# First batch's scores in strips, row terms spread by TensorE, and one chunk in the last expert turn

## Chip, cores and metric

The kernel runs on one core of one Trainium2 chip. The metric is the device time of one execution in microseconds. The time before is the median of three executions, 1789.89 us (1788.31 to 1790.67).

## What is computed

One layer of graph attention and then one layer of experts, over 8 batches of 2048 nodes with 256 features, all in float32:

```python
h = layernorm(x) @ W                                   # (8, 2048, 256)
s1, s2 = h @ a[:256], h @ a[256:]
e = leaky_relu(s1[:, :, None] + s2[:, None, :], 0.2)
attention = softmax(where(adj > 0, e, -9e15), axis=-1)
x = x + elu(attention @ h)
f = layernorm(x)
p = softmax(relu(f @ router_w1 + router_b1) @ router_w2 + router_b2)
top_w, top_i = top_k(p, 2); r = softmax(top_w)
y_e = relu(relu(f @ w1[e] + b1[e]) @ w2[e] + b2[e]) @ w3[e] + b3[e]   # 6 experts
x = x + sum over the two chosen experts of r * y_e
```

## The kernel before

Every engine runs a program written out by hand; the order on an engine is the order of its code, and semaphores join the engines (`wait_ge(sem, value)` ahead of an instruction, `.then_inc(sem, 1)` behind it).

**Attention stage** (`attend_stage`). A half `G` is 1024 nodes (16 halves, two for each batch), a step `(G, s)` is one of 16 blocks of 128 neighbours. In step n the vector engine makes `q` (`weigh`, L1029) out of the row terms `r_row`, the column terms `bent` and the adjacency bytes. ScalarE rounds it to `p_hi` (`to_hi`, L819), the vector engine makes the remainder `p_lo` (`to_lo`, L1036), and TensorE adds the products into four PSUM banks `acc` with 12 matmuls of 512 columns (`step`, L635). In the first batch each step also turns one of 32 pieces of the adjacency matrix into bytes (`convert`, L1017). A piece is a 512 KB load into one of four slots (`load_adj`, L413), and load p waits until convert p-4 is done. Four converts (`EARLY = 4`) stand ahead of the loop over steps, and step n holds convert n+4.

**Prologue, first batch.** TensorE takes the mean of W (L730) and the vector engine centres W into `wc` and `wac`. TensorE then makes two scores for each token (L699), with 128 tokens as the stationary operand and 2 columns moving, 16 tiles of 128 tokens. For later batches it does so in strips (`strip_scores`, L708): `wac` padded to 32 columns is stationary, 64 tokens move in each of four column strips, ScalarE copies the bank (`copy_scores`, L836), and `turn_scores` (L718) puts the tokens back on partitions. Then come small operations on 16 columns up to `r_col`, the row terms with a token on each partition. They are needed along the free axis on all partitions: TensorE transposes `r_col` (L724), the vector engine copies it to `rT` (`row_copy`, L1101), SyncE's queue saves it to memory (`save_rows`, L432) and loads it back repeated over all partitions (`load_rows`, L428). Meanwhile `token_stats` (L1048) and `token_moments` (L1052) give the layer norm's terms, ScalarE takes their root (`std1`) and scales the tokens (`scale_group`, L848), and `group_hi` (L855) and `group_lo` (L1105) split them for TensorE.

**Expert stage** (`expert_stage`). Tokens were scattered into a list for each expert. A list is cut into chunks of 512 tokens, and a turn takes `PAIR = 2` chunks, h = 0 and 1. `TURNS` is 35, from 64 full chunks and at most 5 more of rounding: 69 chunks in 70 places, so that place 69 (turn 34, h = 1) is idle whatever the routing is, with its list rows and output rows in padding. In a turn TensorE does layers 0 and 1 for both chunks (L1778) and then the last (L1791), ScalarE evicts with two relus (L1826, L1828), the vector engine makes remainders (L1900), and ScalarE and the vector engine finish `y` (L1840, L1914). GpSimd then adds `y` to the output with one indirect DMA for each 128 tokens (L1743), four for a chunk. Ahead of a chunk's first add it waits on `added[0]` and `added[1]` for the values in `adds_i`. Inside a list nothing new is asked; where a list begins, and for every idle chunk, all adds issued so far must have landed:

```python
dve.scalar_tensor_tensor(starts_part, owners, float(PARTS), starts_part, ALU.is_ge, ALU.max)
```

## Time and profile before

| | before |
|---|---|
| median of 3 executions | 1789.89 us |
| profiled execution, its own time | 1789.84 us |
| its span, first to last instruction | 1788.0 us |
| TensorE, VectorE, ScalarE, GpSimd busy | 93%, 87%, 71%, 45% |

The span is shorter than the time by 1.84 us. Busy shares are means over two stages and a prologue. In the prologue and in the tail no engine is close to its share, so those two places are read instruction by instruction.

### The profile page before, as it was taken

Reading aid. Unit: us, or ns where it says so; the run is one execution under the profiler, and the core shown is the slowest. Engines: PE = TensorE matmul, PEld = TensorE weight load, DVE = VectorE, ACT = ScalarE, POOL = GpSimd, SP = SyncE. Lnnn points to the kernel's source line nnn. Section 1 sums busy time; section 2 is a strip of 40 time slices with the busy share of each in tenths; the row PEclk is TensorE's granted clock in tenths of the full one; section 3 lists DMA queues with packets and bytes.
Section 4 is the critical chain, followed back from the end, with each engine's and each line's share of the span. In section 5 each row is a group of like instructions: output and inputs, shape, how many; then the busy total and the mean of one; then the engine's idle time right before and its main releaser. Section 6 shows DMA issues by size and latency. Waiting matters only on the chain. (4 is left out here: it accounts for less than half of the span.)

```text
span 1788.0 us, 32074 instructions
## 1 busy us (share of the span) xinstructions
PE 1663.1 (93%) x9332; PEld 1369.2 (77%) x9333; DVE 1547.1 (87%) x3584; ACT 1264.4 (71%) x2105; POOL 799.8 (45%) x581
## 2 busy tenths in 40 slices
PE   3899999999999999999999947899999999999994
PEld 3687777877877877877778826788888888888883
DVE  5999989989989889899899786788888888888883
ACT  3458668577776876686686635777887887887883
POOL 1000004413521441342244256777767766676775
PEclk9999999999999999999999977999999999999997
DMA  7743324435244344334233266566665665665654
GB/s 245 248 150 103 118 72 154 134 115 164 87 136 137 100 143 145 102 128 142 95 107 107 86 224 208 113 111 103 125 105 100 124 107 100 124 108 95 127 82 50
DMA packets 149454, 224.63 MB, mean 126 GB/s; under 512 B 14448, under 2 KB 117488, under 8 KB 149104
## 3 DMA queue, kind: packets, MB, share of 16 engines
q1 hardware_dynamic: 96656, 152.64, 26.6%
q0 software_dynamic: 52704, 70.83, 22.6%
q8 instruction: 48, 0.79, 0.2%
q14 instruction: 46, 0.38, 0.1%
HBM read 131.53 MB, written 91.87 MB: 125 GB/s over the span
## 5 line engine op out<-in xcount | busy, mean ns | idle before, releaser
L635 PE MATMUL acc<-arena 128*128 128x512 f32 x3072 | 774.9, 404 | 30.4 <-DVE arena L1036 28.2
L635 PEld LDWEIGHTS acc<-arena 128*128 128x128 f32 x3072 | 571.2, 189 | 173.1 <-DVE arena L1036 28.1
L1743 POOL DMA_INDIRECT out<-bytes,token x280 | 465.3, 1662 | 199.7 <-issue 107.5
L575 POOL DMA_INDIRECT lists<-xrow,pos x224 | 286.3, 1278 | 547.3 <-DVE xrow L1253 483.0
L819 ACT ACTIVATE arena<-q,faint 128x1024 fp32r<-128x1024 f32 x256 | 294.1, 1149 | 125.6 <-DVE q L1029 124.2
L1029 DVE SCALAR_TENSOR_TENSOR q<-r_row,bent,bytes 128x1024 f32<-128x1024 f32 x256 | 326.1, 1274 | 2.5 <-DMA r_row<-row_terms 2.2
L1036 DVE SCALAR_TENSOR_TENSOR arena<-q,faint,arena 128x1024 fp32r<-128x1024 f32 x256 | 326.7, 1276 | 0.0
L1826 ACT ACTIVATE relu<-ps_a,bias 128x512 f32<-128x512 f32 x280 | 193.4, 691 | 71.4 <-DVE bias L1867 39.1
L1900 DVE TENSOR_TENSOR a_lo<-relu,a_hi 128x512 fp32r<-128x512 f32 x280 | 192.5, 688 | 38.0 <-ACT a_hi L1828 29.9
L1828 ACT ACTIVATE a_hi<-ps_a,bias 128x512 fp32r<-128x512 f32 x280 | 191.9, 685 | 0.0
L1791 PE MATMUL ps_y<-arena,a_hi 128*128 x1120 | 182.1, 284 | 0.0
L1840 ACT ACTIVATE bytes<-ps_y,weight 128x256 f32<-128x256 f32 x280 | 117.7, 472 | 52.1 <-PE ps_y L1791 50.3
L1791 PEld LDWEIGHTS ps_y<-arena,a_hi 128*128 128x128 f32 x1120 | 150.7, 188 | 0.2
L648 PE MATMUL z<-wc,U 128*128 128x258 f32 x496 | 127.8, 379 | 0.0
L1914 DVE SCALAR_TENSOR_TENSOR bytes<-b_cur,weight,bytes 128x256 f32<-128x256 f32 x280 | 119.7, 479 | 5.9 <-ACT bytes L1840 1.7
L1890 DVE TENSOR_TENSOR x_lo<-ps_x,x_hi 128x512 fp32r<-128x512 f32 x140 | 90.0, 685 | 32.1 <-ACT x_hi L1815 32.1
L1791 PE MATMUL ps_y<-arena,a_lo 128*128 x560 | 110.7, 279 | 0.0
L648 PEld LDWEIGHTS z<-wc,U 128*128 128x128 f32 x496 | 93.5, 189 | 16.7
L1815 ACT ACTIVATE x_hi<-ps_x 128x512 fp32r<-128x512 f32 x140 | 76.1, 600 | 40.3 <-PE ps_x L1760 40.3
L1760 PE MATMUL ps_x<-ident,bytes 128*128 128x128 f32 x560 | 76.3, 280 | 29.1 <-DMA bytes<-lists 19.3
L873 ACT ACTIVATE e<-z,rden 128x256 f32<-128x256 f32 x120 | 56.8, 473 | 62.4 <-DVE rden L1111 61.8
L568 POOL PARTITION_ALL_REDUCE peak<-top x8 | 6.6, 830 | 208.9 <-DVE top L1075 208.7
(243 smaller groups left out, 2473.2 us busy)
## 6 DMA issues: line engine op xcount, KB each, us to landing
bytes<-lists SPq DMA_DIRECT2D x70, 520.0 KB, 4.9
xbuf<-x SPq DMA_DIRECT2D x56, 512.0 KB, 4.1
xres<-x SPq DMA_DIRECT2D x32, 512.0 KB, 5.1
xrow<-adjT SPq DMA_DIRECT2D x32, 512.0 KB, 5.3
out<-xres SPq DMA_DIRECT2D x32, 512.0 KB, 3.1
xT_tok<-xT SPq DMA_DIRECT2D x56, 256.0 KB, 3.6
r_row<-row_terms SPq DMA_DIRECT2D x16, 512.0 KB, 4.4
out<-bytes,token POOLq DMA_INDIRECT x280, 3.9
```

The source lines that it names most:

```text
L575: pool.indirect_dma_start(A["lists"], bass.IndirectOffsetOnAxis(ap=pos_of(g)[:, u, k:k + 1].bitcast(U32), axis=0), rows_of(n)[:, u % QUAD, ...
L635: done = pe.matmul(acc[a][:, :], gs[:, s, cols], ps[:, n % PRING, ins], start=(s == 0 and i == 0), stop=(s == SLOTS - 1 and i == 2), skip_ ...
L648: done = pe.matmul(z_of(n)[:, 0:PW], U[:, k, tile * P:(tile + 1) * P], wc[:, k, :], start=(k == 0), stop=(k == KF - 1))
L819: act.activation(p_hi[:, n % PRING, :], q[:, n % QRING, :], ACT.Identity, bias=faint[:, g // BH % 2, s:s + 1]).then_inc(hi_ready, 1)
L1029: dve.scalar_tensor_tensor(q[:, n % QRING, :], r_row[:, ih, :], bent[:, b % 2, s:s + 1], t.adj[:, s, ih * HALF:(ih + 1) * HALF], ALU.max, ...
L1036: dve.scalar_tensor_tensor(p_lo[:, n % PRING, :], q[:, n % QRING, :], faint[:, g // BH % 2, s:s + 1], p_hi[:, n % PRING, :].bitcast(F32), ...
L1743: pool.indirect_dma_start(A["out"], bass.IndirectOffsetOnAxis(ap=token[:, s, h, u:u + 1].bitcast(U32), axis=0), y[:, s, h, u, :], None, bo ...
L1791: last = pe.matmul(ps_y[u // 2][:, u % 2, :], a, w, start=(i == 0 and u % 2 == 0), stop=(i == len(products) - 1), skip_group_check=True)
L1826: act.activation(relu[:, i % 2, :], ps_a[h][m][:, :], ACT.Relu, bias=bias[:, s, h, l, m:m + 1]).then_inc(relu_ready, 1)
L1828: act.activation(a_hi[h][:, m, :], ps_a[h][m][:, :], ACT.Relu, bias=bias[:, s, h, l, m:m + 1]).then_inc(ahi_ready, 1)
L1900: dve.tensor_tensor(a_lo[h][:, m, :], relu[:, i % 2, :], a_hi[h][:, m, :].bitcast(F32), ALU.subtract).then_inc(alo_ready, 1)
L1914: dve.scalar_tensor_tensor(y[:, s, h, u, :], b3_cur[:, s, h, :], weight[:, s, h, u:u + 1], y[:, s, h, u, :], ALU.mult, ALU.add).then_inc(y ...
```

## The change

Three parts.

1. The first batch's scores are made with `strip_scores`, `copy_scores` and `turn_scores` like those of later batches. The transposed tokens `xT0` and `xT1` come in chunks of 256 tokens. `wac` and `wc` are centred ahead of the token statistics.
2. The row terms of the first half (1024 of them) no longer go through memory. `spread_rows` repeats a column of `r_col` as stationary operand against the identity, eight times, into two of the banks `acc`, and the vector engine copies these to `r_row` (128x512 twice). The second half still goes through memory. The order of the prologue changes on every engine: eight converts stand ahead of the loop in place of four, four of them ahead of `score_copy`; `to_lo(0)` moves out of the loop; `scale_group(0, 2)` moves into it; on SyncE's queue six adjacency loads now come ahead of `save_rows`.
3. In the last turn (`alone`) only chunk 68 is done. Its 512 tokens are split into two blocks of 256 that take the places of h = 0 and 1, and GpSimd issues four adds in place of eight.

```diff
-        EARLY = 4
+        EARLY = 2 * STAGES
...
+            for p in range(STAGES, 2 * STAGES + 2):
+                load_adj(p)
             save_rows(0)
-            load_rows(0, 0)
-            for p in range(STAGES, STAGES + EARLY):
+            load_rows(0, 1)
+            for p in range(2 * STAGES + 2, STAGES + EARLY):
                 load_adj(p)
-            load_rows(0, 1)
...
+            def spread_rows():
+
+                pe.wait_ge(cols_ready, C_ROW)
+                for tile in range(HT):
+                    done = pe.matmul(acc[tile // QUAD][:, tile % QUAD * P:(tile % QUAD + 1) * P],
+                                     r_col[:, tile:tile + 1].to_broadcast([P, P]), t.ident[:, :], start=(tile % QUAD == 0),
+                                     stop=True, skip_group_check=True)
+                done.then_inc(rows_spread, 1)
...
-            for tile in range(HT):
-                done = scores(lambda k: xT0[:, k, tile * P:(tile + 1) * P], tile, tile == 0)
-                if tile % 2:
-                    done.then_inc(s_ready, 1)
...
+            for half, (arrived, source) in enumerate(((xT0_in, xT0), (xT1_in, xT1))):
+                pe.wait_ge(arrived, 16)
+                for c in range(BT // 4):
+                    strip_scores(source[:, c, :, :], half * (BT // 4) + c)
             pe.wait_ge(ident_ready, 1)
+            turn_scores(0)
             pe.wait_ge(norm, N_RAW)
+            spread_rows()
             turn_rows_terms(0)
...
+            copy_scores(0)
             columns(0)
             row_terms(0)
             scale_group(0, 0)
             group_hi(0, 0)
+            to_hi(0)
             scale_group(0, 1)
             group_hi(0, 1)
-            to_hi(0)
-            scale_group(0, 2)
...
+        def alone(c):
+
+            return isinstance(c, int) and c == TURNS - 1
+
+        def block_of(c, h):
+
+            if not alone(c):
+                return h, slice(0, CHUNK), slice(0, CHUNK)
+            return 0, slice(h * CHUNK // PAIR, (h + 1) * CHUNK // PAIR), slice(0, CHUNK // PAIR)
...
             def turn(c, s):
-                for h in range(PAIR):
+                for h in range(1 if alone(c) else PAIR):
                     before = [pool.value_load(t.adds_i[0:1, i, bass.ds(c * PAIR + h, 1)], min_val=1,
...
-            pool.wait_ge(added[0], (TURNS + 1) // 2 * TU * 16)
+            pool.wait_ge(added[0], ((TURNS + 1) // 2 * TU - CU) * 16)
             pool.wait_ge(added[1], TURNS // 2 * TU * 16)
```

The vector engine's order from the first batch's row bound to the first steps is the part of the prologue on which the most rests. `bytes<-xrow` is a convert, `q<-r_row` is `weigh`, `arena<-q` is `to_lo`, `arena<-xbuf` is `group_lo`. Before:

```order
L1101 COPY rT<-X 16x128 [waits r_turned]
L1017 TENSOR_SCALAR bytes<-xrow 128x1024 [waits adj_in1]
L1017 TENSOR_SCALAR bytes<-xrow 128x1024 [waits adj_in2]
L1017 TENSOR_SCALAR bytes<-xrow 128x1024 [waits adj_in3]
L1105 TENSOR_TENSOR arena<-xbuf,arena 128x1024 [waits ghi_ready]
L1029 SCALAR_TENSOR_TENSOR q<-r_row,bent,bytes 128x1024 [waits adj_ready,cols_ready,r_in0]
L1029 SCALAR_TENSOR_TENSOR q<-r_row,bent,bytes 128x1024 [waits adj_ready]
L1105 TENSOR_TENSOR arena<-xbuf,arena 128x1024 [waits ghi_ready]
L1017 TENSOR_SCALAR bytes<-xrow 128x1024 [waits adj_in0,small_in,const_zero]
L1029 SCALAR_TENSOR_TENSOR q<-r_row,bent,bytes 128x1024 [waits adj_ready]
L1036 SCALAR_TENSOR_TENSOR arena<-q,faint,arena 128x1024 [waits hi_ready]
```

And the same stretch of the changed kernel:

```order
L1305 COPY r_row<-acc 128x512 [waits rows_spread]
L1305 COPY r_row<-acc 128x512
L1038 SCALAR_TENSOR_TENSOR q<-r_row,bent,bytes 128x1024 [waits adj_ready,cols_ready,rows_copied]
L1111 TENSOR_TENSOR arena<-xbuf,arena 128x1024 [waits ghi_ready]
L1045 SCALAR_TENSOR_TENSOR arena<-q,faint,arena 128x1024 [waits hi_ready]
L1038 SCALAR_TENSOR_TENSOR q<-r_row,bent,bytes 128x1024 [waits adj_ready]
L1107 COPY rT<-X 16x128 [waits r_turned]
L1023 TENSOR_SCALAR bytes<-xrow 128x1024 [waits adj_in2]
L1023 TENSOR_SCALAR bytes<-xrow 128x1024 [waits adj_in3]
L1111 TENSOR_TENSOR arena<-xbuf,arena 128x1024 [waits ghi_ready]
L1023 TENSOR_SCALAR bytes<-xrow 128x1024 [waits adj_in0,small_in,const_zero]
L1038 SCALAR_TENSOR_TENSOR q<-r_row,bent,bytes 128x1024 [waits adj_ready]
```

The copy to `rT` moved from ahead of the first `weigh` to behind the second, and the first `to_lo` moved ahead of the second `weigh`.

SyncE's queue issues all loads and stores of the stage. `xrow<-adjT` is an adjacency piece, `row_terms<-rT` is `save_rows`, `r_row<-row_terms` is `load_rows`. Before, from the store of the zeros on:

```order
L452 DMA out<-e 128x4x256 [waits zero_ready]
L432 DMA row_terms<-rT 16x128 [waits norm]
L428 DMA r_row<-row_terms 128x1024 [waits r_saved]
L413 DMA xrow<-adjT 128x1024 [waits adj_ready] x4
L428 DMA r_row<-row_terms 128x1024 [waits r_saved]
L413 DMA xrow<-adjT 128x1024 [waits adj_ready]
L419 DMA xT_tok<-xT 128x512 [waits s_ready] x2
```

And in the changed kernel:

```order
L454 DMA out<-e 128x4x256 [waits zero_ready]
L415 DMA xrow<-adjT 128x1024 [waits adj_ready] x6
L434 DMA row_terms<-rT 16x128 [waits norm]
L430 DMA r_row<-row_terms 128x1024 [waits r_saved]
L415 DMA xrow<-adjT 128x1024 [waits adj_ready] x3
L421 DMA xT_tok<-xT 128x512 [waits s_ready] x2
```

Pieces 4 to 9 moved ahead of the save, and pieces 10, 11 and 12 stand behind the save and the load that waits for it.

GpSimd's program behind its loop of turns, before (`adds_i` is the table of values to wait for):

```order
L1735 TENSOR_LOAD adds_i
L1735 ISA x2
L1743 DMA out<-bytes,token 16896x256 [waits added1,token_ready,added0,y_ready]
L1743 DMA out<-bytes,token 16896x256 [waits y_ready] x3
L1735 TENSOR_LOAD adds_i
L1735 ISA x2
L1735 TENSOR_LOAD adds_i
L1735 ISA x2
L1743 DMA out<-bytes,token 16896x256 [waits added1,token_ready,added0,y_ready]
L1743 DMA out<-bytes,token 16896x256 [waits y_ready] x3
L1606 UNCONDITIONAL_BRANCH [waits added1,added0]
```

And in the changed kernel:

```order
L1764 TENSOR_LOAD adds_i
L1764 ISA x2
L1764 TENSOR_LOAD adds_i
L1764 ISA x2
L1772 DMA out<-bytes,token 16896x256 [waits added1,token_ready,added0,y_ready]
L1772 DMA out<-bytes,token 16896x256 [waits y_ready] x3
L1619 UNCONDITIONAL_BRANCH [waits added1,added0]
```

The second group of four adds and the wait ahead of it are gone.

## Rows read from the trace of the kernel before

**Rows 1.** Timeline of GpSimd's adds: start us, length us, instruction, [idle before <-what ended it].

```profile
1760.37 1.54 POOL L1743 DMA_INDIRECT out<-bytes,token  x1 [0.31 <-issue]
1765.21 1.54 POOL L1743 DMA_INDIRECT out<-bytes,token  x1 [3.30 <-DVE bytes L1914]
...
1770.77 1.55 POOL L1743 DMA_INDIRECT out<-bytes,token  x1 [0.30 <-issue]
1775.25 1.54 POOL L1743 DMA_INDIRECT out<-bytes,token  x1 [2.92 <-issue]
...
1780.79 1.54 POOL L1743 DMA_INDIRECT out<-bytes,token  x1 [0.30 <-issue]
```

**Rows 2.** Chain that ended last, in order of time, tail: start us, length us, what.

```profile
1774.41 0.02 POOLq L86
```

**Rows 3.** Timeline of the last turn, ScalarE and VectorE.

```profile
1748.34 0.69 ACT L1826 ACTIVATE relu<-ps_a,bias 128x512 f32<-128x512 f32 x1 [0.94 <-DVE bias L1867]
...
1759.02 0.84 ACT L1840 ACTIVATE bytes<-ps_y,weight 128x256 f32<-128x256 f32 x2 [0.20 <-issue]
...
1763.91 0.88 DVE L1914 SCALAR_TENSOR_TENSOR bytes<-b_cur,weight,bytes 128x256 f32<-128x256 f32 x2 [0.47 <-ACT bytes L1840]
```

**Rows 4.** Timeline of the prologue, from the scores to the first row terms.

```profile
13.17 6.99 PE L699 MATMUL X<-wac,U 128*128 128x2 f32 x32 [3.43 <-DVE wac L1277]
...
21.49 0.31 ACT L926 ACTIVATE std<-mv,eps 128x16 f32<-128x16 f32 x1
...
27.02 0.19 DVE L1062 COPY raw_s<-X 128x32 f32<-128x32 f32 x1 [6.90 <-PE X L699]
...
29.53 0.22 ACT L832 ACTIVATE r_col<-row 128x16 f32<-128x16 f32 x1 [0.20 <-DVE row L1084]
...
30.44 0.27 DVE L1101 COPY rT<-X 16x128 f32<-16x128 f32 x1
...
32.96 0.33 SPq L428 DMA_DIRECT2D r_row<-row_terms  x1
```

**Rows 5.** Timeline of the prologue, the first steps.

```profile
37.20 2.48 DVE L1029 SCALAR_TENSOR_TENSOR q<-r_row,bent,bytes 128x1024 f32<-128x1024 f32 x2 [2.22 <-DMA r_row<-row_terms]
38.52 1.15 ACT L819 ACTIVATE arena<-q,faint 128x1024 fp32r<-128x1024 f32 x1 [1.74 <-DVE q L1029]
39.59 1.22 DVE L1105 TENSOR_TENSOR arena<-xbuf,arena 128x1024 fp32r<-128x1024 f32 x1
...
44.06 18.21 PE L635 MATMUL acc<-arena 128*128 128x512 f32 x67 [13.80 <-DVE arena L1036]
...
46.72 0.69 DVE L1017 TENSOR_SCALAR bytes<-xrow 128x1024 uint8<-128x1024 int32 x1
```

**Rows 6.** DMA view of 33.2 to 33.6: issue, count, KB, us to landing.

```profile
xrow<-adjT SPq DMA_DIRECT2D x1, 512.0 KB, 6.0
```

**Rows 7.** Timeline, a later batch's scores: one chunk's strips, a step, the copy.

```profile
78.44 0.43 PE L708 MATMUL X<-xT_tok,wac 128*32 128x64 f32 x16 [3.08 <-DMA xT_tok<-xT]
...
79.44 3.01 PE L635 MATMUL acc<-arena 128*128 128x512 f32 x12
...
83.11 0.60 ACT L836 ACTIVATE packed<-X 128x512 f32<-128x512 f32 x1 [3.96 <-PE X L708]
```

**Rows 8.** The page: a vector operation on 512 elements that reads PSUM.

```profile
L1890 DVE TENSOR_TENSOR x_lo<-ps_x,x_hi 128x512 fp32r<-128x512 f32 x140 | 90.0, 685 | 32.1 <-ACT x_hi L1815 32.1
```

**Rows 9.** Windows, step matmuls alone: stretch, us, PE and PEld busy (count), clock, DMA.

```profile
44.00:49.00 5.00, 4.94 (x12) 3.95 (x13) 1.00 0.86 302
```

**Rows 10.** Timeline of the first batch's second half, TensorE and VectorE.

```profile
117.11 5.81 PE L635 MATMUL acc<-arena 128*128 128x512 f32 x24
...
132.69 0.27 PE L724 MATMUL X<-ident,r_col 128*16 128x128 f32 x1
...
133.00 0.28 DVE L1101 COPY rT<-X 16x128 f32<-16x128 f32 x1
...
141.70 3.04 PE L635 MATMUL acc<-arena 128*128 128x512 f32 x12 [1.22 <-DVE arena L1036]
```

More of the change, by code:

```diff
@@ L695, in count_ranks, with strip_scores @@
                 done.then_inc(rank_ready, 1)
-            def scores(source, tile, first):
-                for k in range(KF):
-                    done = pe.matmul(first_scores[:, tile, :], source(k), wac[:, k, 0:2], start=(first and k == 0),
-                                     stop=(k == KF - 1), skip_group_check=True)
-                return done
-            def strip_scores(b, c):
-                pe.wait_ge(xT_in[c % 2], ((b - 1) * 4 + c // 2 + 1) * 16)
+            def strip_scores(source, c):
                 for k in range(KF):
@@ L1283, in _ @@
                 token_moments(0, tile)
+            for p in range(STAGES):
+                convert(p)
             score_copy(0)
@@ L1289, in _ @@
             row_bounded(0)
-            convert(0)
             token_scale(0)
```

128 lines of the change are left out of this document (71 added, 57 removed).

## Prediction

> **What bounds the kernel now.** I read the page first, then the chain that ended last, then the timelines of the prologue and of the tail, because the change touches nothing between them. The profile's page has TensorE at 93% and VectorE at 87%, as the table above says. Over the middle a microsecond is therefore worth something only if it moves both engines, and a shift made in the prologue is carried to the end, since the waits in between are on other engines or on a load issued a little before. The ends are different. In the tail GpSimd alone sets the end: its adds start 1.85 us apart inside a chunk, with gaps ahead of the last two chunks [rows 1]. Ahead of place 69 the last add of chunk 68 started at 1770.77, the queue moves on at 1774.41 [rows 2], and the next add starts at 1775.25: 3.64 us to land and 0.84 to restart. That is the wait of an idle chunk for all adds so far. In the prologue TensorE's first step waits for `to_lo`, which stands behind the row terms' way through memory and the scores [rows 4, 5].
>
> **The tail.** Before, eight adds run from 1765.21 on, and the last starts at 1780.79; what follows it takes 1788.0 - 1780.79 = 7.2 us. Now there are four, and the last starts where the fourth did, at 1770.77. The end comes 1780.79 - 1770.77 = 10.0 us earlier. This holds if chunk 68's first add still starts at 1765.21. Its row names VectorE as releaser, but that is the last `y` of place 69 (1763.91 + 0.88), which this chunk does not need. The gap from 1760.37 to 1765.21 is 4.84, close to the 4.48 of the next one, so it is the landing of chunk 67's last add. The new last turn must have its `y` by then. ScalarE starts the turn at 1748.34 and does 16 relus of 256 columns at 0.42 (0.84 for two, [rows 3]), 6.7 us, then four copies at 0.42 with the last layer in between; even with 3 us more for the hand-overs `y` is done by about 1760, 5 us early. Halving the blocks is thus worth nothing by itself and costs nothing. **-10.0 us**, bounds -9.6 and -10.4 from the two gap lengths.
>
> **The prologue, up to the row terms.** ScalarE's root of the variances ends at 21.80 and is tied to loaded tokens and VectorE's moments, which keep their place. The new scores come earlier than that. One chunk in strips takes 0.43 at TensorE's full rate [rows 7]. At this place it runs at the lower one: in the first 5 us of steps there are 12 matmuls of 512 columns, 0.42 each [rows 9], against 0.24 later (5.81 for 24, [rows 10]); the granted clock in that row says 1.00 all the same, so here I go by the pace, which is that of 1.2 GHz. Eight chunks at 0.86 are 6.9 us, and from 13.17, where the scores begin at the latest, they end by 20.1. The scores are off the path, and ScalarE's place in the order is the new limit: `packed` is copied from 21.8 to 22.4 (0.60, [rows 7]). The turn is eight weight loads of 128 columns. At this clock one costs 6.99 / 32 = 0.22 [rows 4], together 1.75, and 0.4 for the first load and the end: `score_copy` starts at 24.6 in place of 27.02, **-2.4**. The four converts ahead of it (4 x 0.69) stand in VectorE's idle time of 6.90 ahead of 27.02 [rows 4], end before 24.6, and are hidden by the same wait. The chain of small operations stays, so `r_col` is ready at 29.75 - 2.4 = 27.3.
>
> **Spreading the row terms.** 16 matmul instructions (eight, two each in float32). No row has this form. Below it lies the 0.22 of a weight load when the 128 columns move under the next load, above it twice that, 0.44, when they do not; it is nearest to the row of [rows 4], where both overlap. 16 x 0.22 = 3.5, and 0.4 for start and end: 31.2. The other bound gives 34.7. Then two copies of 512 elements out of PSUM. A convert of 1024 elements SBUF to SBUF takes 0.69 [rows 5], by which a copy would be 0.35; the operation on 512 elements that reads PSUM takes 0.685 [rows 8]. I take 1.3 for both, against 0.7 at the other end. `weigh(0)` starts at 32.5 in place of 37.20, **-4.7**.
> The Trainium skill (VectorE: DVE Perf Modes, Why PSUM operands drop a tier) has float32 with a PSUM operand at the single rate, which speaks for the higher price; by the lower one the sum would be 0.6 us better.
>
> **From there to the steps.** `to_hi(0)` follows 1.3 behind and takes 1.15, `group_lo` fills that time, and `to_lo(0)` runs 35.0 to 36.3. TensorE's first step starts near 36.5 in place of 44.06. That looks like -7.5 but is not the shift, because VectorE then owes work that it had done before. An operation on 1024 elements starts about 1.2 before the next and a convert 0.6, as each overlaps the next by 0.09 (39.59 against 37.20 + 2.48, [rows 5]). In its order: `weigh(1)` 1.2, `rT` at 37.4 (0.25), two converts 1.2, `group_lo` 1.15, convert, weigh, convert, weigh 3.6, `to_lo(1)` 1.2. It asks for convert 10 at 44.8; the matching place before is 46.72 [rows 5]. **-1.9** if the piece is there.
> It is not. Piece 10 stands on SyncE's queue behind `save_rows`, which waits for the copy to `rT`, now late. Before, the `rT` copy started at 30.44, the load of rows was issued at 32.96 for 0.33 and the piece behind it at 33.3, landing after 6.0 [rows 4, 6]: 8.9 us from copy to landing. From 37.4 that is 46.3; with fewer loads behind it perhaps 45.4. I take 45.9, a stall of 1.1. What is late next is everything of VectorE's: the shift in the first half is 45.9 - 46.72 = **-0.8**. VectorE goes without a break from 39.59 on, and TensorE follows.
>
> **Four converts fewer in the loop.** Steps 24 to 27 lose one each, 0.6 a piece, 2.4 in all. Until 132.69 TensorE is bound by its own work, 24 matmuls in 5.81 and then a projection, with no idle time ahead of either, and VectorE's copy to `rT` at 133.00 waits for TensorE's transposition at 132.69 + 0.27 [rows 10]. So three of the four are lost against that wait. The fourth stands behind it, where TensorE waits for VectorE (1.22 at 141.70): **-0.6**.
>
> Sum: -10.0 - 0.8 - 0.6 = -11.4. The profiled execution was 1789.84, and the median of the runs 1789.89 is the same: **1778.4 us**.
>
> **Rivals.**
> *The prologue gives all it has.* The piece lands in time (-1.9) and all four converts count (-2.4): -14.3, 1775.5 us. For it: loads issued alone land sooner than the 6.0. Against it: the `rT` row at 133.00 that starts right as TensorE ends.
> *The prologue costs.* Spreading takes 0.44 an instruction, `weigh(0)` starts at 36.0, `rT` at 40.9, the piece lands 49.4, which is 2.7 behind before; with -0.6 and -10.0: -7.9, 1781.9 us. The forecast and this one differ in one row, the length of the 16 matmuls.
> *TensorE stays at 1.2 GHz (the slower side).* The first step now runs alone from 36.5 to 41.6 at the lower clock, and then TensorE waits for `to_lo(1)` until about 45. If the clock does not rise behind such gaps through the first batch, a step costs 12 x 0.43 = 5.1 in place of 3.1 (half of 5.81, and a share of a projection). Six such steps eat the 11.4 us; all of the first half would give 1789.84 - 11.4 + 16 x 2.0 = 1810. Against it: behind an idle time of 3.08 at 78.44 twelve matmuls took 3.01 [rows 7], and the first steps ran at the lower pace before, too [rows 9], so that a slow step or two is already in the time.
> By the Trainium skill (TensorE: Matmul & The Clock Gate, Why this matters for your kernels) an idle gap between bursts puts the engine back to the lower clock; the row at 79.44 does not show it for its gap, and this gap is longer.
> *The last chunk does not shrink the tail*, because the adds of 68 start later: it would need `y` later than 1765, and there are 5 us to spare. Were they late by half a chunk, 5 us, the time would be 1783.4; it has part of the 0.03 below for what is unseen.
>
> **How the numbers follow.** Forecast 0.65, all of the prologue 0.15, costly prologue 0.14, clock 0.03, something unseen 0.03. The forecast's own range is 1777.0 to 1779.8. For 8 in 10 the range reaches into both neighbours, 1775.4 to 1781.8. About 0.2% (3.6 us) is what a measurement of this kernel can tell from no change. The first three cases are all past it, 0.94; within it 0.03, slower 0.03.
>
> **What would show it.** Tail: 276 adds in place of 280, the last about 7.2 us ahead of the end, `y` done before GpSimd's gap. Prologue: `raw_s` near 24.6 with ScalarE's copy right behind the root; 16 matmuls in about 3.5 us; `weigh(0)` near 32.5; TensorE's first step near 36.5 and then idle; a VectorE wait on `xrow` ahead of its eleventh convert; a VectorE wait on `r_turned` near 132. The prediction is wrong if the last add of chunk 67 does not move by the prologue's shift, or if piece 10 lands later than 47.

## Result and the profile after

| | before | after |
|---|---|---|
| median of the runs on one chip | 1790.28 us (4 runs, 1788.31 to 1792.85) | 1774.60 us (4 runs, 1773.69 to 1776.06) |
| profiled execution, its own time | 1789.84 us | 1774.01 us |
| its span | 1788.0 us | 1772.2 us |

The ratio is 0.9917, 95% interval 0.9905 to 0.9929: 14.9 us faster (12.7 to 17.0). The forecast was 11.4 us faster, 1778.4, with a range of 1775.4 to 1781.8. The median of 1774.60 lies 0.8 below that range. The ratio, put on the prediction's base of 1789.89, gives 1775.0 with an interval of 1772.9 to 1777.2, which reaches into it. So the way and the mechanism were forecast, and the size was met only at the edge. In the experiments below one execution of the changed kernel, of 2087.09 us at a granted clock of 0.75, is left out of its median and ratio. The shares of the engines are the same as before (TensorE 93%, VectorE 87%). As before, the middle tells little and the two ends are read row by row.

**The tail.** GpSimd's timeline after, from the last add of chunk 67 on (start, length, instruction, [idle before <-what ended it]); it answers to [rows 1]:

```profile
1754.85 1.54 POOL L1772 DMA_INDIRECT out<-bytes,token  x1 [0.30 <-issue]
1759.58 1.54 POOL L1772 DMA_INDIRECT out<-bytes,token  x1 [3.19 <-issue]
...
1765.14 1.55 POOL L1772 DMA_INDIRECT out<-bytes,token  x1 [0.30 <-issue]
```

The gap ahead of chunk 68 has stayed (1759.58 - 1754.85 = 4.73, before 4.84), the gap ahead of place 69 is gone with its four adds. From the last add of chunk 67 to the last add of all it is 10.29 us, before 1780.79 - 1760.37 = 20.42. What follows the last add takes 7.06 (before 7.21). Together, 10.13 and 0.15, that is -10.3 us in the tail. ScalarE and VectorE are done long before, as these rows of the last turn show (they answer to [rows 3]):

```profile
1743.48 0.47 ACT L1858 ACTIVATE relu<-ps_a,bias 128x256 f32<-128x256 f32 x1 [0.94 <-DVE bias L1900]
...
1752.13 0.84 ACT L1873 ACTIVATE bytes<-ps_y,weight 128x256 f32<-128x256 f32 x2 [0.68 <-PE ps_y L1822]
```

```profile
1752.64 0.88 DVE L1949 SCALAR_TENSOR_TENSOR bytes<-b_cur,weight,bytes 128x256 f32<-128x256 f32 x2 [0.57 <-ACT bytes L1873]
```

The last `y` ends at 1753.5, 6 us ahead of the add at 1759.58.

**The prologue.** TensorE's timeline after, to set beside [rows 4, 5]:

```profile
11.45 1.94 PE L706 MATMUL X<-U,wac 128*32 128x64 f32 x64 [0.98 <-DVE wc L1281]
15.82 1.94 PE L706 MATMUL X<-xbuf,wac 128*32 128x64 f32 x64 [2.44 <-DMA xbuf<-xT]
23.32 1.84 PE L716 MATMUL z<-ident,packed 128*128 128x8 f32 x8 [5.56 <-ACT packed L840]
28.07 3.75 PE L724 MATMUL acc<-ident,r_col 128*128 128x128 f32 x16 [2.91 <-ACT r_col L836]
...
37.18 5.46 PE L640 MATMUL acc<-arena 128*128 128x512 f32 x12 [5.14 <-DVE arena L1045]
45.54 4.59 PE L640 MATMUL acc<-arena 128*128 128x512 f32 x12 [2.90 <-DVE arena L1045]
```

VectorE's timeline after, beside [rows 4, 5]:

```profile
17.31 2.90 DVE L1057 BATCH_NORM_STATS2 stats<-xres 128x6 f32<-128x256 f32 x8 [2.76 <-DMA xres<-x]
...
25.20 0.19 DVE L1068 COPY raw_s<-z 128x32 f32<-128x32 f32 x1
...
31.86 1.29 DVE L1305 COPY r_row<-acc 128x512 f32<-128x512 f32 x2 [1.99 <-PE acc L724]
33.19 1.28 DVE L1038 SCALAR_TENSOR_TENSOR q<-r_row,bent,bytes 128x1024 f32<-128x1024 f32 x1
...
38.09 0.27 DVE L1107 COPY rT<-X 16x128 f32<-16x128 f32 x1
...
46.48 0.69 DVE L1023 TENSOR_SCALAR bytes<-xrow 128x1024 uint8<-128x1024 int32 x1 [0.99 <-DMA xrow<-adjT]
```

The first step of TensorE starts 6.9 us sooner (37.18, before 44.06), and yet the convert at the matching place in VectorE's order, that of step 2, starts only 0.24 us sooner (46.48, before 46.72). It is piece 10 here, counted from zero, and was piece 6 before, since eight converts and not four now stand ahead of the loop. In between TensorE waits 2.90 for the next `to_lo`, and VectorE works off what it owes and then waits 0.99 for piece 10.

### The profile page after: what moved, and what is told of

It reads as the page before. It is cut to its first block and busy times, and to the rows that moved or that the text cites. A ratio compares the mean times of both kernels' runs of the same rounds, so it can differ in the third digit from the quotient of the medians.

```text
span 1772.2 us, 32173 instructions
## 1 busy us (share of the span) xinstructions
PE 1651.6 (93%) x9396; PEld 1357.3 (77%) x9397; DVE 1545.8 (87%) x3582; ACT 1259.2 (71%) x2102; POOL 793.4 (45%) x577
## 5 line engine op out<-in xcount | busy, mean ns | idle before, releaser
L1772 POOL DMA_INDIRECT out<-bytes,token x276 | 458.7, 1662 | 194.9 <-issue 105.6
L1858 ACT ACTIVATE relu<-ps_a,bias 128x512 f32<-128x512 f32 (+1 forms) x280 | 191.7, 685 | 69.9 <-DVE bias L1900 38.9
L1934 DVE TENSOR_TENSOR a_lo<-relu,a_hi 128x512 fp32r<-128x512 f32 (+1 forms) x280 | 190.3, 680 | 35.5 <-ACT a_hi L1860 28.3
L1860 ACT ACTIVATE a_hi<-ps_a,bias 128x512 fp32r<-128x512 f32 (+1 forms) x280 | 190.3, 680 | 0.0
```

Of the source, the lines that this page charges most:

```text
L1772: pool.indirect_dma_start(A["out"], bass.IndirectOffsetOnAxis(ap=token[:, s, h, u:u + 1].bitcast(U32), axis=0), y[:, s, h, u, :], None, bo ...
L1858: act.activation(relu[:, i % 2, own], ps_a[h][m][:, own], ACT.Relu, bias=bias[:, s, chunk, l, m:m + 1]).then_inc(relu_ready, 1)
L1860: act.activation(a_hi[h][:, m, own], ps_a[h][m][:, own], ACT.Relu, bias=bias[:, s, chunk, l, m:m + 1]).then_inc(ahi_ready, 1)
L1934: dve.tensor_tensor(a_lo[h][:, m, own], relu[:, i % 2, own], a_hi[h][:, m, own].bitcast(F32), ALU.subtract).then_inc(alo_ready, 1)
```

## Experiments

Each kernel was profiled once and timed in five or six executions (eleven for the prologue alone and for the kernel before again) beside the kernel before on the same chip. The kernels of one table share its executions of the kernel before. Each table is from another chip, the last one from two, and the ratios, not the medians, are what can be set side by side across them.

### One part alone, and the changed kernel again

| kernel | median | ratio to before, 95% interval |
|---|---|---|
| before (17 runs) | 1787.50 | |
| tail alone | 1776.93 | 0.9942, 0.9928 to 0.9957 |
| prologue alone | 1785.70 | 0.9990, 0.9981 to 0.9998 |
| changed, again | 1776.11 | 0.9929, 0.9916 to 0.9943 |
| changed, loads first | 1773.24 | 0.9920, 0.9907 to 0.9932 |

**Tail alone**: the kernel before with part 3 of the change.

```diff
-                for h in range(PAIR):
+                for h in range(1 if alone(c) else PAIR):
...
-            pool.wait_ge(added[0], (TURNS + 1) // 2 * TU * 16)
+            pool.wait_ge(added[0], ((TURNS + 1) // 2 * TU - CU) * 16)
```

> The kernel before with the last turn alone changed (one chunk, four adds fewer). Theory (the tail's term of the sum was right): 10.0 us faster than before, 9.5 to 10.5, ratio 0.9944, and the last adds 1.85 us apart with one gap of 4.8 ahead of chunk 68. Rival (the tail gave part of the surplus of 4 us): 12 or more.

Measured: 0.0058 of 1787.5 is 10.4 us (7.7 to 12.9). GpSimd's timeline of this kernel at the end:

```profile
1757.12 1.54 POOL L1759 DMA_INDIRECT out<-bytes,token  x1 [0.30 <-issue]
...
1767.49 1.55 POOL L1759 DMA_INDIRECT out<-bytes,token  x1 [0.30 <-issue]
```

The tail after chunk 67 is 10.37 us long to its last add, as in the changed kernel. But look at where it begins. Up to this add GpSimd's program is that of the kernel before, and the last add of chunk 67 started at 1760.37 there [rows 1], 3.25 us later. The other engines already work on the changed last turn by then; whether the edit or the execution made the difference is seen below, where the kernel before is profiled again.

**Prologue alone**: the kernel before with parts 1 and 2.

```diff
-        EARLY = 4
+        EARLY = 2 * STAGES
...
+            turn_scores(0)
             pe.wait_ge(norm, N_RAW)
+            spread_rows()
```

> The changed prologue with the last turn as before. Theory (steps as predicted, the rest luck of loads and of the clock): 1.4 us faster than before, 0.5 to 2.5. Rival (the prologue's order gives more than its shift at step 31, by something later in the program): 4 to 6 us faster, and a trace whose shift against before grows behind step 31.

Measured: 0.0010, 1.8 us (0.4 to 3.4). VectorE's timeline:

```profile
46.03 0.69 DVE L1023 TENSOR_SCALAR bytes<-xrow 128x1024 uint8<-128x1024 int32 x1 [0.84 <-DMA xrow<-adjT]
```

The convert of step 2 starts 0.69 sooner than before, behind much the same wait for piece 10 as in the changed kernel. The two parts together are 12.2 us.

**Changed, again.**

> The changed kernel again, for a second trace and a narrower interval. Theory (luck): the jumps of the first trace at the waits on transposed tokens (near 184, 433, 563, 684, 813 us) come at other places or sizes, and the gain lies between 11.4 and 15.7. Rival (fixed by the program): the same jumps within 0.3 us, and a gain of 15 to 16.

Measured: 12.7 us (10.2 to 15.0) by the ratio, against 14.9 in the first comparison, inside the range of my theory. In the traces the two executions stay within 1.0 us of each other through the whole attention stage, so most of the jumps come at the same places, though not all within the rival's 0.3. Behind it they part: the last add of chunk 67 starts at 1758.44, 3.6 later than in the first trace of the same program (1754.85).

**Loads first**: pieces 10 and 11 are loaded ahead of the save of the row terms.

```diff
-            for p in range(STAGES, 2 * STAGES + 2):
+            for p in range(STAGES, STAGES + EARLY):
                 load_adj(p)
             save_rows(0)
             load_rows(0, 1)
-            for p in range(2 * STAGES + 2, STAGES + EARLY):
-                load_adj(p)
```

> The changed kernel with adjacency pieces 10 and 11 loaded ahead of the save of the row terms. Theory (piece 10 is late because it stands behind the save): the wait of 0.99 on it ahead of the eleventh convert is gone, to_lo(2) starts 1.0 earlier, and the time is 0.5 to 1.0 us under the changed kernel. Rival (VectorE's stall hides under something else): no wait there, but the same time.

Measured: 1773.24. VectorE's timeline:

```profile
45.31 0.67 DVE L1021 TENSOR_SCALAR bytes<-xrow 128x1024 uint8<-128x1024 int32 x1
```

The wait is gone, and convert 10 starts 1.17 us sooner than in the changed kernel. The piece had stood behind the save, as predicted. The shift lasts: `to_lo` of step 28 starts at 138.36, in the changed kernel at 139.56. By the medians it is 2.9 us, more than the 1.0 of my theory, but the intervals of the two ratios overlap, so the rows are the better measure.

### What in the prologue is worth something, and where the rest is lost

| kernel | median | ratio to before, 95% interval |
|---|---|---|
| before (15 runs) | 1788.27 | |
| before, profiled again | 1788.13 | 1.0003, 0.9994 to 1.0012 |
| row terms by memory | 1776.54 | 0.9936, 0.9922 to 0.9950 |
| old scores | 1774.04 | 0.9923, 0.9909 to 0.9936 |
| turn earlier | 1753.29 | 0.9807, 0.9794 to 0.9820 |

**Before, profiled again**, with no edit.

> The kernel before once more, unchanged, for a second profiled execution of it. In the first one TensorE's clock fell at 576 to 579 us and steps lost 1.5 us there, and some loads of tokens came 0.5 to 1 us late. If the extra 4 us between the profiled executions of before and after are such luck, this execution has a span 2 to 4 us shorter than 1788.0 with the same prologue (weigh of step 0 at 37.2, first step at 44.1) and the same tail (7.2 us behind the last add), and its attention stage is 2 to 3 us ahead of the first one by its end. If instead the change itself earns those 4 us in the middle, the span is again within 1 us of 1788.0.

Measured: span 1785.6, 2.4 us shorter. GpSimd's timeline has the last add of chunk 67 and the last add of all at:

```profile
1757.74 1.54 POOL L1743 DMA_INDIRECT out<-bytes,token  x1 [0.31 <-issue]
...
1778.21 1.54 POOL L1743 DMA_INDIRECT out<-bytes,token  x1 [0.30 <-issue]
```

1757.74 against 1760.37 for the same program. So about 2.6 of the 5.5 us by which chunk 67 came sooner in the changed kernel (1754.85) belong to the one execution of before, not to the change. They were lost in the attention stage, as I had expected: its last `to_lo` starts at 1011.40 in the first execution and at 1008.09 in this one. With the changed kernel's own spread of 3.6 us at this add, the 2.9 that are left can't be read as the prologue's gain either.

**Row terms by memory**: the changed kernel with the first half's row terms saved and loaded again.

```diff
-            spread_rows()
...
-            for p in range(STAGES, 2 * STAGES + 2):
+            for p in range(STAGES, 2 * STAGES):
                 load_adj(p)
             save_rows(0)
+            load_rows(0, 0)
+            for p in range(2 * STAGES, 2 * STAGES + 2):
+                load_adj(p)
             load_rows(0, 1)
...
-            dve.wait_ge(rows_spread, 1)
-            for i in range(HT // QUAD):
-                dve.tensor_copy(r_row[:, 0, i * QW:(i + 1) * QW], acc[i][:, :]).then_inc(rows_copied, 1)
```

> The changed kernel, except that the first half's row terms go through memory again: no spreading matmuls, no copies out of PSUM, the copy to rT ahead of converts 5 and 6, the save and the load of rows on SyncE's queue ahead of pieces 10 to 12. My theory: the spread shortens the way to the first step but moves little, since VectorE owes the same work and piece 10 stands behind the save in the changed kernel. Here rT is copied near 28.5, the rows land near 35.0, weigh(0) starts at 35 to 35.5 in place of 33.19, group_lo fills part of the wait, and convert 10 is asked for with its piece already there, at 46.0 to 46.8 in place of 46.48. Shift of the steps 4 to 20 against the changed kernel -0.5 to +0.5 us, median 1774 to 1777. Rival: the spread is worth what it moves weigh(0) by, 2 us or more, and the median is 2 to 5 us above the changed kernel.

Measured: 1776.54, in the range of my theory, but its mechanism fell. SyncE's queue:

```profile
28.71 0.34 SPq L434 DMA_DIRECT2D row_terms<-rT  x1
32.11 0.34 SPq L430 DMA_DIRECT2D r_row<-row_terms  x1
```

VectorE's timeline:

```profile
36.36 1.28 DVE L1035 SCALAR_TENSOR_TENSOR q<-r_row,bent,bytes 128x1024 f32<-128x1024 f32 x1 [3.87 <-DMA r_row<-row_terms]
...
48.39 0.69 DVE L1023 TENSOR_SCALAR bytes<-xrow 128x1024 uint8<-128x1024 int32 x1
```

The save took 3.4 us to land among the loads of pieces and the load of rows another 4.2, and `weigh(0)` came 3.2 us later than in the changed kernel, where I had put 2.1. Convert 10 has no wait for its piece, as expected, and is still 1.91 us later; so is `to_lo` of step 28 (141.48, in the changed kernel 139.56). Spreading the row terms by TensorE is thus worth 1.9 us at the steps, with the order of loads that goes with it. The ratios point the same way (0.9936 against 0.9929 and 0.9917), but their intervals overlap, and by the times alone this can't be told from nothing.

**Old scores**: the changed kernel with the first batch's scores made tile by tile, 2 columns moving.

```diff
-            for half, (arrived, source) in enumerate(((xT0_in, xT0), (xT1_in, xT1))):
-                pe.wait_ge(arrived, 16)
-                for c in range(BT // 4):
-                    strip_scores(source[:, c, :, :], half * (BT // 4) + c)
+            pe.wait_ge(xT0_in, 16)
+            for tile in range(HT):
+                done = scores(lambda k: xT0[:, k, tile * P:(tile + 1) * P], tile, tile == 0)
...
-            turn_scores(0)
```

> The changed kernel, except that the first batch's scores are made tile by tile again, with 128 tokens stationary and 2 columns moving, without the copy to packed and the turn. My theory: the scores are off the path once W is centred ahead of the statistics, since they start near 11.5 and need 7 us for each half: 128 pairs at 0.11 end near 25.5, against 25.20 for the copy to raw_s in strips; the copy starts at 25.3 to 26.0 and the steps 4 to 20 are 0 to 0.8 us later than in the changed kernel, median 0 to 1 us above it. Rival: strips are what moves the row terms, and without them raw_s is back near 27.0 and the steps 1.8 us or more later.

Measured: 1774.04, no slower. TensorE's timeline of the scores, and VectorE's of the copy behind them:

```profile
11.12 6.99 PE L704 MATMUL X<-wac,U 128*128 128x2 f32 x32 [0.98 <-DVE wc L1294]
17.97 6.97 PE L704 MATMUL X<-wac,xbuf 128*128 128x2 f32 x32
```

```profile
24.97 0.19 DVE L1081 COPY raw_s<-X 128x32 f32<-128x32 f32 x1 [1.13 <-PE X L704]
```

The old scores take 13.8 us where the strips take 3.9, and `raw_s` is copied at 24.97 where it was 25.20: the root of the variances and the turn stand in the strips' way. What had moved the scores forward is that W is centred ahead of the statistics: these old scores start 2.05 us sooner than in the kernel before (11.12, before 13.17 [rows 4]), and the copy comes exactly 2.05 sooner (24.97, before 27.02). The strips themselves are worth nothing here, and the rival of this run fell.

**Turn earlier**: one line of the changed kernel, in TensorE's loop.

```diff
-                    if s == 9 and G % 2 == 1 and bn is not None:
+                    if s == 8 and G % 2 == 1 and bn is not None:
                         ...
                         turn_rows_terms(bn)
```

> The changed kernel with one edit: the transposition of the next half's row terms stands in TensorE's order one step sooner, at step 8 of an odd half in place of step 9. My theory: three of the four converts that left the first batch's loop were lost against VectorE's wait on r_turned near 132, because TensorE gets there late. One step sooner takes 3 us off this wait wherever it exists. In the first batch the steps from 28 on are 1.5 to 2 us earlier than in the changed kernel, and in later batches VectorE's waits on r_turned (22 us in all over six of them) shrink to under 8 us; but TensorE is bound by its own work around most of them, so the median falls by 1 to 5 us only. Rival: TensorE alone binds there, VectorE's wait is slack, and the time stays within 1 us, or TensorE itself waits for the column terms and loses up to 1 us a batch.

Measured: 1753.29, 21 to 23 us below the two medians of the changed kernel (20 to 22 by the ratios), four times what I had thought the most. The waits of VectorE (us in total, times, longest us), in the changed kernel:

```profile
DVE rT L1107 <- PE X L731: 23.6, 7, 3.7
```

In the kernel with the earlier turn this row is gone. VectorE's timeline of the first batch with the earlier turn:

```profile
129.77 1.28 DVE L1045 SCALAR_TENSOR_TENSOR arena<-q,faint,arena 128x1024 fp32r<-128x1024 f32 x1
130.97 0.27 DVE L1107 COPY rT<-X 16x128 f32<-16x128 f32 x1
```

In the changed kernel:

```profile
129.99 1.28 DVE L1045 SCALAR_TENSOR_TENSOR arena<-q,faint,arena 128x1024 fp32r<-128x1024 f32 x1
132.77 0.28 DVE L1107 COPY rT<-X 16x128 f32<-16x128 f32 x1 [1.51 <-PE X L731]
```

Up to `to_lo` at 129.8 the two differ by 0.22 us, at the copy by 1.80. The 1.6 us gained in between are, within 0.2, the three converts that I had called lost: they pay once nothing waits there. In the later batches the two kernels part by 3 us each: from one batch's copy to `rT` to the next it is 124.2 us in the mean of the changed kernel, and 121.2 with the earlier turn. Why is seen in a table by windows (busy us and count of PE, PEld, DVE, ACT, POOL, then clock, DMA share, GB/s), of the same stretch of two later batches, in the changed kernel:

```profile
226.00:282.00 56.00, 53.96 (x249) 42.45 (x248) 48.38 (x112) 42.95 (x71) 7.92 (x7) 1.00 0.30 100
350.00:406.00 56.00, 53.93 (x249) 42.44 (x248) 48.47 (x112) 42.98 (x71) 16.84 (x15) 1.00 0.36 118
```

and with the earlier turn:

```profile
224.00:277.00 53.00, 53.00 (x252) 42.74 (x250) 48.53 (x112) 43.11 (x70) 8.25 (x7) 1.00 0.31 105
345.00:398.00 53.00, 53.00 (x252) 42.74 (x250) 48.66 (x112) 43.18 (x70) 17.03 (x15) 1.00 0.37 125
```

The same work on VectorE and ScalarE stands in 53 us in place of 56, and TensorE has no idle time left. VectorE asked for the transposition while TensorE still had 12 matmuls ahead of it, lost up to 3.7 us, and TensorE then waited for the `to_lo` that came late. Each engine waited once for the other, and the profile showed only parts of it: 2.0 us a batch as TensorE's idle time (its 10.6 us of waits for `to_lo` between 170 and 1020 us are gone too). The third microsecond lies in TensorE's busy time, 53.96 against 53.00 for about as many matmuls; since the ends of matmuls are modelled, where in it isn't shown.

### Do the gains add, and what sets the first batch

| kernel | median | ratio to before, 95% interval |
|---|---|---|
| before (9 runs) | 1787.76 | |
| before with the earlier turn | 1768.62 | 0.9892, 0.9873 to 0.9911 |
| loads first and earlier turn | 1753.16 | 0.9805, 0.9790 to 0.9820 |
| converts put off | 1753.50 | 0.9804, 0.9790 to 0.9818 |
| before (9 runs, another chip) | 1790.32 | |
| converts on GpSimd | 1756.58 | 0.9809, 0.9794 to 0.9824 |

**Before with the earlier turn**: the kernel before, and nothing but that one line.

> The kernel before with nothing of the change, only the transposition of row terms at step 8 in place of step 9. Six of the seven waits of 3.2 to 3.7 us on it lie in batches 2 to 7, where the two kernels are the same, and go: 19 to 20 us. In the first batch the kernel before has hardly such a wait, since its four extra converts fill it, so there nothing is won. My theory: 1767.5 to 1769.5, and the whole change on top of it is worth 14 to 16 us (to 1753.3) where it was worth 12 to 14 before, because its converts now count in full. Rival: the gains only add, the change is worth the same 12 to 13 us, and this kernel has 1765.3 to 1766.3.

Measured: 1768.62, as expected. 19.1 us by the medians without any of the change. The change, with loads first, is worth 0.9892 - 0.9805 (the row below) = 0.0087 on top of it, 15.5 us. By the two intervals that can be anything from 11 to 20, so the times do not exclude the rival that the gains only add. The rows speak for the converts counting in full: `to_lo` of step 28 starts at 140.25 here and at 137.75 in the changed kernel with the earlier turn, 2.5 sooner, where the steps' own shift (0.43 at the third `to_lo`) and four converts at 0.6 make 2.8.

**Loads first and earlier turn**: both edits above.

> The changed kernel with both edits that helped: pieces 10 and 11 loaded ahead of the save of the row terms, and the transposition of row terms at step 8 in place of step 9. The stall on piece 10 (0.8 us at 46.26 with the earlier transposition alone) lies in a stretch where VectorE sets the pace, up to TensorE's last wait for it at 64.4 us. My theory: the two add, the steps from 4 on are 0.8 to 1.2 us earlier than with the earlier transposition alone, and the median is 1752.0 to 1752.8 where that alone had 1753.29. Rival: with TensorE bound everywhere the 0.8 is taken up by its first later wait for a load, and the time stays within 0.3 us of 1753.3.

Measured: 1753.16, the lowest median of all, 34.6 us below the kernel before beside it and 21 to 23 below the changed kernel. Against the earlier turn alone it is 0.1 us, which can't be told from nothing: the rival held. The steps from 4 on come 0.5 sooner, where my theory had 0.8 to 1.2.

**Converts put off**: the changed kernel with the earlier turn, and four converts and a `group_lo` moved off VectorE's way to `to_lo(1)`.

```diff
-        EARLY = 2 * STAGES
+        EARLY = STAGES
...
-            for p in range(STAGES + 2, EARLY):
-                convert(p)
-            group_lo(0, 1)
...
-                    if EARLY + n < PIECES:
+                    if STAGES + 2 <= EARLY + n < PIECES:
                         convert(EARLY + n)
...
                     if 0 < n < STEPS:
                         to_lo(n)
+                    if n == 1:
+                        group_lo(0, 1)
```

> The changed kernel with the earlier transposition, and with VectorE's debt of the first steps put off: converts 7 and 8 no longer stand ahead of the loop, the loop converts piece n+4 in step n from step 2 on in place of n+8, and the second group_lo stands behind to_lo(1). In the kernel with the earlier transposition alone TensorE does step 0 at 37.1 to 41.6, waits 3.9 us for to_lo(1) at 44.2, and waits once more 1.5 us at 64.4; from then on it is bound by its own work. My theory: VectorE has slack later, so four converts (2.4 us), a group_lo (1.2 us) and the stall on piece 10 (0.8 us) can leave the way to to_lo(1): it starts near 39.8, TensorE goes from step 0 to step 1 with little idle time, and of the 5.4 us of waits 3.5 to 5.0 are gained, median 1748.3 to 1749.8. Rival: the converts put off come back in steps 24 to 27 and the loads that wait for them are late, or TensorE runs longer at its lower clock, and no more than 1.5 us are left.

Measured: 1753.50, nothing won; the rival held. TensorE's timeline of this kernel, then of the earlier turn alone:

```profile
42.25 3.01 PE L638 MATMUL acc<-arena 128*128 128x512 f32 x12 [0.38 <-DVE arena L1043]
47.52 12.72 PE L638 MATMUL acc<-arena 128*128 128x512 f32 x48 [2.25 <-DVE arena L1043]
61.35 3.03 PE L638 MATMUL acc<-arena 128*128 128x512 f32 x12 [1.11 <-DVE arena L1043]
...
133.87 3.02 PE L638 MATMUL acc<-arena 128*128 128x512 f32 x12 [0.43 <-DVE arena L1043]
```

```profile
45.50 14.04 PE L640 MATMUL acc<-arena 128*128 128x512 f32 x48 [3.86 <-DVE arena L1045]
...
64.36 3.03 PE L640 MATMUL acc<-arena 128*128 128x512 f32 x12 [1.50 <-DVE arena L1045]
...
135.78 3.09 PE L640 MATMUL acc<-arena 128*128 128x512 f32 x12
```

Step 1 comes 3.25 us sooner and a step near 61 still 3.0; at 134 only 1.9 are left, and from step 28 on 0.9. I had taken TensorE's lack of waits behind 64.4 as proof that VectorE has slack there. It has none (windows of VectorE alone: busy us, clock, DMA share, GB/s):

```profile
66.00:76.00 10.00, 10.00 (x18) 0.93 0.78 269
...
126.00:136.00 10.00, 10.00 (x11) 1.00 0.38 108
```

Over the seven windows of 10 us VectorE is busy 69.89 of 70. Work put off inside the first batch is paid inside the first batch.

**Converts on GpSimd**: loads first and earlier turn, and six of the first batch's converts on the idle engine.

```diff
+            def convert(p):
+                pool.wait_ge(adj_in[p % STAGES], (p // STAGES + 1) * 16)
+                pool.tensor_scalar(t.adj[:, p % BT, p // BT * HALF:(p // BT + 1) * HALF], adj_stage[:, p % STAGES, :], 0.0,
+                                   None, ALU.is_gt).then_inc(adj_pooled, 1)
+
+            for p in by_pool[:4]:
+                convert(p)
...
-                    if EARLY + n < PIECES:
+                    if EARLY + n < PIECES and EARLY + n not in by_pool:
                         convert(EARLY + n)
```

> The changed kernel with pieces 10 and 11 loaded ahead of the save, the earlier transposition, and six of the first batch's converts (pieces 12, 16, 20, 24, 28 and 32, counted from one) on GpSimd, which has nothing else to do there. The run with the converts put off gave back in steps 24 to 27 what it had gained, with VectorE busy 69.9 of the 70 us from 66 to 136 us, so VectorE's work in sum sets the first batch's length and not its order. My theory: six converts of 0.60 us less on VectorE make the steps from 28 on 2.5 to 3.6 us earlier than in the kernel with both edits (median 1753.16), median 1749.5 to 1751, if GpSimd needs under 3 us for one and does not slow VectorE. Rival: TensorE sets the length from step 6 on, as its waits suggest, and nothing over 0.5 us is gained. Third: GpSimd and VectorE hinder each other, VectorE's operations beside a GpSimd convert take longer (1.28 us for q and arena, 0.68 for a convert alone), and the time is the same or worse, 1753 to 1757.

Measured: 1756.58 beside a before of 1790.32, a ratio of 0.9809 where it was 0.9805 without this edit: no gain. GpSimd's timeline, then VectorE's beside the first of these converts, then the same `weigh` in the kernel with loads first and earlier turn:

```profile
44.02 7.85 POOL L596 TENSOR_SCALAR bytes<-xrow 128x1024 uint8<-128x1024 int32 x1 [15.54 <-DMA xrow<-adjT]
...
111.43 2.81 POOL L596 TENSOR_SCALAR bytes<-xrow 128x1024 uint8<-128x1024 int32 x1 [8.18 <-issue]
```

```profile
49.32 1.88 DVE L1056 SCALAR_TENSOR_TENSOR q<-r_row,bent,bytes 128x1024 f32<-128x1024 f32 x1
```

```profile
50.52 1.27 DVE L1036 SCALAR_TENSOR_TENSOR q<-r_row,bent,bytes 128x1024 f32<-128x1024 f32 x1
```

A convert takes GpSimd 2.8 to 7.9 us where VectorE needs 0.68. Beside the six converts most operations of VectorE kept their length, but eight grew, by 0.1 to 0.9 us each (this one from 1.27 to 1.88). Over all that ran beside them I add up 4.2 us, against the 3.6 that six converts save. `to_lo` of step 20 is no further ahead of the kernel without this edit than that of step 0 was (0.8 us both). The third theory held.

## Why the prediction was right

**The tail** was forecast at -10.0 with bounds -9.6 and -10.4. The traces have -10.3 and the kernel with the tail alone 10.4. Both reasons held: `y` was done 6 us early, and the gap ahead of chunk 68 is the landing of chunk 67's last add, not VectorE's work, since it kept its length (4.73) when that work was gone.

**The row terms.** `raw_s` at 25.20 for 24.6. The 0.6 is late data: the last statistics waited for their tokens until 17.31, before until 16.42, and the root of the variances ended at 22.70 in place of 21.80. The spread took 3.75 us for 16 instructions, 0.21 from one to the next, which is the lower bound (0.22), so the costly-prologue rival fell by the row that was named for it. The copies took 1.29 for 1.3. `weigh(0)` started at 33.19 for 32.5, `to_lo(0)` at 35.69 for 35.0, TensorE's first step at 37.18 for 36.5: each late by the same 0.6 to 0.7.

**The stall on piece 10** was forecast at 1.1 and is 0.99 in the changed kernel and 0.84 with the prologue alone, and it went when the pieces were loaded ahead of the save. The convert of step 2 stood at -0.24 and -0.69 in the two kernels, for a forecast of -0.8. This was the step that a reader would least see in the diff, and a shift of TensorE's first step by -6.9 us (forecast -7.5) was worth a tenth of that at most, because of it and of VectorE's debt.

**The four converts.** -0.6 was forecast, three lost against VectorE's wait for the turned row terms near 132. The wait is there (1.51 at 132.77), a turn one step earlier gave back 1.6 us at exactly this place, and `to_lo` of step 28 starts 0.83 sooner than in the first execution of before, 0.6 more than the 0.24 of step 2. But the row at 133.00 that I leaned on, with no idle time ahead of it, is that of one execution. In its second the kernel before waits there too, 0.71 at 133.70, and with the tail alone 1.18 at 134.24. Against those two the same `to_lo` is 1.5 to 2.5 sooner in the three executions of the changed prologue. The term was right for the trace it was read from; in the other two the gap was larger by 0.7 and 1.2 us.

**The clock** did what the rival on TensorE's clock said, but only for a moment. The windows after, step matmuls alone (us, PE and PEld busy, clock, DMA share, GB/s):

```profile
37.00:42.00 5.00, 4.82 (x11) 3.79 (x12) 0.50 0.22 79
45.00:50.50 5.50, 4.59 (x12) 3.32 (x12) 0.69 1.02 388
51.00:60.00 9.00, 8.77 (x36) 6.28 (x35) 1.00 0.78 264
```

The first step, behind 5.14 us of idle time, ran at a granted 0.50, the level of 1.2 GHz, and took 5.46. The second, behind 2.90 more, took 4.59. From 51 us on it is 1.00, and 36 matmuls take 8.77. VectorE set the pace in all of this stretch, since TensorE still waited 0.62 for the third step's `to_lo` at 50.76; so the slow matmuls cost nothing.
The Trainium skill (TensorE: Matmul & The Clock Gate, Why this matters for your kernels) has an idle gap put the engine back to the lower clock; the row of 37 to 42 us agrees (1.00 from 33 to 35.9 us, 0.50 here), and that it cost nothing is this kernel's doing.
One of the two rows that the prediction held against this rival was the luck of one execution: twelve matmuls in 3.01 us behind an idle time of 3.08 [rows 7]. The same step in the second execution of before, and with the tail alone, TensorE's timelines:

```profile
79.36 4.48 PE L635 MATMUL acc<-arena 128*128 128x512 f32 x12
```

```profile
79.78 4.61 PE L635 MATMUL acc<-arena 128*128 128x512 f32 x12
```

The granted clock is 0.50 near 80 us in both. Here it did cost time: the turned row terms come 0.7 and 1.2 us later at 133, which is the wait of the paragraph on the converts. The length of the gap alone does not tell which way it goes, since the longest idle time just ahead was 2.13 in the one and 3.31 in the other. None of the three executions of the changed prologue shows this fall, but some with the earlier turn do.

**What was off.** The sum of 11.4 was short by 1.3 to 3.5 us. The parts measured apart are 10.4 + 1.8 = 12.2; the whole was 12.7 in one comparison and 14.9 in the other, with intervals that share 12.7 to 15.0. The tail's term was short by 0.3 to 0.4, and the prologue's, for which I gave 1.4, measured 1.8; with its interval of 0.4 to 3.4 the times alone don't show that it was mis-sized. The traces say more. Start times of three instructions, us:

| execution | `to_lo` of step 28 | last `to_lo` | last add of chunk 67 |
|---|---|---|---|
| before | 140.40 | 1011.40 | 1760.37 |
| before, again | 141.09 | 1008.09 | 1757.74 |
| tail alone | 141.63 | 1008.83 | 1757.12 |
| prologue alone | 139.16 | 1006.41 | 1756.19 |
| changed | 139.56 | 1007.65 | 1754.85 |
| changed, again | 139.50 | 1007.88 | 1758.44 |

The lower three have the changed prologue. In the mean they are 1.6, 2.1 and 1.9 us ahead of the upper three, in accord with the 1.8. One pair of traces can't show it. Between the first two profiled executions the shift was -0.8 us at step 28, nothing near 500 us and -4.0 at 820; -1.5 of it came near 570 us, where the granted clock of before fell to 0.50 for one step. So the premise that a shift made in the prologue is carried to the end holds in the mean of three, not from row to row. And the sign that I had named, that the last add of chunk 67 moves by the prologue's shift, could not have been read: it moved by 5.5 us, while executions of one program differ there by 2.6 (before) and 3.6 (changed).
What is left open is the rest, 0.5 us in the one comparison and 2.7 in the other. The rival in which the prologue gives all it has, 14.3 in sum, comes nearest to the 14.9, but by luck: its piece did not land in time, and its converts did not all count. The base explains none of this, since each ratio is taken beside the kernel before on the same chip (its medians on four chips: 1787.5, 1788.3, 1787.8 and 1790.3). Whether the 2.2 us between the two comparisons of the changed kernel are chance or the chip was not settled.

**What it missed altogether.** The row `rT` [rows 10], which I used only to cost the converts at nothing, stood for a wait of 3.7 us in each of six later batches. With the small one of the first batch they make 22 to 24 us, and they lay in both kernels. One line took 19 us off the kernel before.

## What to carry to other kernels

When one engine asks another for a small result (here a transposition of 16 columns), look where that instruction stands in the other engine's order. A wait on an engine that is itself "bound" looks harmless, since both are busy 87% of the time and more, and yet each of the two loses to the other in turn; move the small instruction ahead of the big block. An engine that waits for nothing is not shown to be the bound by that: put off work only where the other engine's own windows have idle time. And before a few us of difference between two traces are explained, profile each of the two kernels more than once: a row with no wait ahead of it in one execution had 0.7 to 1.2 us of waiting in two others.

## What the hardware showed beyond that

The strips were no slower in the prologue than later: 64 matmuls of 64 columns in 1.94 us, 0.49 for a chunk of 16, where I had allowed 0.86 by doubling the 0.43 of [rows 7] for the lower clock. Why the doubling was wrong isn't shown. The granted clock of a trace's first microseconds can't be relied on by itself: with the earlier turn the first twelve matmuls of 512 columns took 4.49 us at a granted 1.00, where 1.00 goes with about 3.0 later on. A save of 8 KB landed after 1.4 us with next to nothing beside it (queued at 38.39, the load that waits for it at 39.80, DMA share 0.01 from 37 to 40 us) and after 3.4 us among loads of 512 KB (28.71 to 32.11). GpSimd's convert of 128x1024 integers took 2.81 at best and 7.85 at worst, and lengthened eight operations of VectorE beside six of them.
